# The stage ahead of a selective scan without GpSimd, its softplus units set between the convolution's chunks

## What was changed

- GpSimd does nothing ahead of the scan or in the output stage. VectorE multiplies delta by u as the last step of a softplus unit. The gating of h is left out ahead of the scan; in the output stage h is computed again from the residual (`modulate`), added to the output products (`add_h`), and the sum is multiplied by ga and added to the residual (`add_gated`).
- The normed tiles have eight buffers, over both `ex` buffers; C's rows are staged in the last rows of `duT`.
- VectorE's order is convolutions 0, 1, 2, softplus units 0, 1, convolution 3, units 2 to 7. ScalarE's and TensorE's orders follow it: a chunk's x products, its copies and its transposes of B stand among the units.
- Two PSUM tiles instead of four carry the units' products; the turned products use a third, `ps_t`, alone, and the transposes of B use `ps_d`.
- In the output stage `zs` has two buffers and the next chunk's `skip_u` stands ahead of this chunk's `add_h`.

```diff
@@ ahead of the scan @@
-                    nb = [ex[0][:, p * C:(p + 1) * C] for p in range(TPC)]
-                    c_out = [ex[1][0:NS, p * BANK:(p + 1) * BANK] for p in range(2)]
-                    gated = poly
+                    NBR = 2 * TPC
+                    nb = [ex[p // TPC][:, p % TPC * C:(p % TPC + 1) * C] for p in range(NBR)]
+                    c_out = [duT[0:NS, NT - 2 + p, :] for p in range(2)]
...
-                    ring = [ps_x, ps_i, ps_d, ps_t]
+                    ring = [ps_x, ps_i]
@@ TensorE @@
                         turn_normed(0)
+                        turn_normed(1)
                         pe.wait_ge(s_w, 16 * 3)
-                        for c in range(CH):
-                            in_products(c)
-                            if c + 1 < CH:
-                                turn_normed(c + 1)
+                        in_products(0)
+                        turn_normed(2)
+                        in_products(1)
+                        turn_normed(3)
+                        in_products(2)
                         x_products(0)
-                        x_products(1)
                         turn_b(0)
                         delta_products(0)
+                        in_products(3)
                         delta_products(1)
+                        x_products(1)
+                        turn_b(1)
+                        delta_products(2)
+                        turn_du(0)
                         x_products(2)
...
@@ ScalarE @@
+                        def soften(v):
                             c, m0, x, _, _ = unit(v)
+                            e = ex[v % 2]
...
+                            for j in range(2):
+                                act.wait_ge(s_x, 2 * v + j + 1)
+                                nc.scalar.activation(e[:, j * BANK:(j + 1) * BANK], x[:, j, :], ACT.Abs,
+                                                     bias=chan[:, m0 + j, TAPS + 1:TAPS + 2]).then_inc(s_ab, 1)
+                            act.wait_ge(s_ab, 2 * v + 2)
+                            nc.scalar.activation(e[:], e[:], ACT.Exp, scale=-1.0).then_inc(s_ex, 1)
+                            act.wait_ge(s_ex, v + 1)
+                            for i in range(NQ):
+                                k = v * NQ + i
...
+                                nc.scalar.activation(square[k % 3][:], e[:], ACT.Square, bias=root[:, i:i + 1],
+                                                     scale=LOG1P[i][0]).then_inc(s_sq, 1)
+                                if i == 1 and v >= 2:
+                                    keep_du(v - 2)
+                                if i == 2 and v % 2 == 0 and v < NV - 2:
+                                    keep_x(v // 2 + 1)
+                                    keep_b(v // 2 + 1)
...
+                        keep_normed(1)
                         keep_in(0)
...
+                        keep_normed(2)
+                        keep_in(1)
+                        keep_normed(3)
+                        keep_in(2)
                         silu(0)
+                        keep_x(0)
+                        keep_b(0)
+                        keep_in(3)
                         silu(1)
...
+                        soften(0)
+                        soften(1)
                         silu(2)
...
+                        soften(2)
+                        soften(3)
                         silu(3)
...
+                        for v in range(4, NV):
+                            soften(v)
@@ VectorE @@
-                                if c:
-                                    dve.wait_ge(s_tr, i - TPC + 1)
-                                nc.vector.scalar_tensor_tensor(out=nb[p], in0=h[c % HR][:, p * C:(p + 1) * C],
+                                if i >= NBR:
+                                    dve.wait_ge(s_tr, i - NBR + 1)
+                                nc.vector.scalar_tensor_tensor(out=nb[i % NBR], in0=h[c % HR][:, p * C:(p + 1) * C],
...
                             nc.vector.tensor_tensor(delta, delta, two(poly[:]), ALU.add).then_inc(s_d, 1)
...
+                            dve.wait_ge(s_us[c], 16)
+                            dve.wait_ge(s_d, (v + 1) * (NQ + 1))
+                            nc.vector.tensor_tensor(part, part, delta, ALU.mult).then_inc(s_du, 1)
+
+                        convolve(0)
+                        convolve(1)
+                        convolve(2)
+                        soften(0)
+                        soften(1)
+                        convolve(3)
+                        for v in range(2, NV):
+                            soften(v)
@@ output stage, VectorE (GpSimd's block is gone in both stages) @@
+                        def modulate(c):
+                            if c:
+                                dve.wait_ge(s_x, c * NB)
+                            for p in range(TPC):
+                                i = lo + c * TPC + p
+                                nc.vector.scalar_tensor_tensor(out=h[:, p, :], in0=tile(resid, i),
+                                                               scalar=mean[:, i:i + 1], in1=mod[:, b, CA, :],
+                                                               op0=ALU.subtract, op1=ALU.mult).then_inc(s_cen, 1)
...
+                        def add_h(c):
+                            dve.wait_ge(s_h, (c + 1) * TPC)
+                            if c:
+                                dve.wait_ge(s_r, c)
                             for n in range(NB):
                                 tiles = slice(n * TPB, (n + 1) * TPB)
                                 dve.wait_ge(s_o, c * NB + n + 1)
...
+                                nc.vector.tensor_tensor(og[:, tiles, :], pso[:, tiles, :], h[:, tiles, :],
+                                                        ALU.add).then_inc(s_x, 1)
+
+                        def add_gated(c):
+                            rows = resid[:, (lo + c * TPC) * C:(lo + (c + 1) * TPC) * C]
+                            dve.wait_ge(s_x, (c + 1) * NB)
+                            nc.vector.tensor_tensor(og[:], og[:], mod[:, b, GA, :].unsqueeze(1).to_broadcast([P, TPC, C]),
+                                                    ALU.mult).then_inc(s_og, 1)
+                            dve.wait_ge(s_og, c + 1)
+                            nc.vector.tensor_tensor(rows, rows, og[:].rearrange("p t c -> p (t c)"),
+                                                    ALU.add).then_inc(s_r, 1)
+
+                        modulate(0)
+                        skip_u(0)
+                        gate(0)
                         for c in range(CH):
...
+                            if c + 1 < CH:
+                                skip_u(c + 1)
+                            add_h(c)
+                            if c + 1 < CH:
+                                gate(c + 1)
+                            add_gated(c)
+                            if c + 1 < CH:
+                                modulate(c + 1)
```

More of the change, by code:

```diff
@@ L322, in adaln_mamba_moe @@
                     ps_d = psum(ph, f"ps_d{b}", [P, 2, BANK])
-                    ring = [ps_x, ps_i, ps_d, ps_t]
+                    ring = [ps_x, ps_i]
                     DEEP = len(ring)
                     (s_w, s_bn, s_ve, s_sd, s_v, s_cen, s_h, s_sqn, s_ms, s_rt, s_nb, s_tr, s_cp, s_mm, s_xm, s_zero, s_cv,
-                     s_u, s_dt, s_cm, s_dtc, s_cc, s_x, s_ab, s_ex, s_rl, s_sq, s_d, s_du, s_bt, s_btc, s_tu, s_tuc,
-                     s_g1, s_gt) = (sem(f"c{b}_{n}") for n in
+                     s_u, s_dt, s_cm, s_dtc, s_cc, s_x, s_ab, s_ex, s_rl, s_sq, s_d, s_du, s_bt, s_btc, s_tu, s_tuc) = (sem(f"c{b}_{n}") for n in
                              ("w", "bn", "ve", "sd", "v", "cen", "h", "sqn", "ms", "rt", "nb", "tr", "cp", "mm", "xm",
                               "zero", "cv", "u", "dt", "cm", "dtc", "cc", "x", "ab", "ex", "rl", "sq", "d", "du",
-                              "bt", "btc", "tu", "tuc", "g1", "gt"))
+                              "bt", "btc", "tu", "tuc"))
                     s_us = [sem(f"c{b}_us{c}") for c in range(CH)]
@@ L374, in turn_normed @@
                                     last = nc.tensor.transpose(ps_t[:, i % 2, k * P:(k + 1) * P],
-                                                               nb[p][:, k * P:(k + 1) * P], ident[:])
+                                                               nb[i % NBR][:, k * P:(k + 1) * P], ident[:])
                                 last.then_inc(s_tr, 1)
@@ L391, in x_products @@
                             if c:
-                                pe.wait_ge(s_dtc, c)
+                                pe.wait_ge(s_btc, c)
                             for m in range(ND):
@@ L405, in turn_b @@
                             pe.wait_ge(s_dtc, c + 1)
[L406 to L409, removed]
                             for j in range(TPC):
                                 i = c * TPC + j
-                                last = nc.tensor.transpose(ps_t[:, c % 2, j * P:(j + 1) * P],
```

(127 more changed lines are left out.)

10 lines of the change are left out of this document (removed).

## What the kernel has to compute

```python
h = layernorm(x) * (1 + ca) + sa
xn = rmsnorm(h, norm_w)
xm, z = split(xn @ W_in.T)
u = silu(causal_conv(xm, conv_w, 4 taps) + conv_b)
dt, Bm, Cm = split(u @ W_x.T, [64, 128])
delta = softplus(dt @ W_dt.T + b_dt)
y = selective_scan(u, delta, -exp(A_log), Bm, Cm) + u * Dp
x = x + ga * ((y * silu(z)) @ W_out.T + h)      # the gated output and the gated h
x = x + gb * ffn(layernorm(x) * (1 + cb) + sb)
```

## The kernel as it stood

| What | Value |
|---|---|
| Median of three runs | 4293.27 us |
| The profiled execution's own time | 4293.42 us |
| Its span in the trace | 4291.6 us |
| Stage ahead of the scan, batch 1: first VectorE operation, last softplus operation (L701), first scan operation | 1546.89, 1739.04, 1749.94 us |
| GpSimd u<-u,xd (L720), 16 of them | 37.6 us, 2349 ns each |
| GpSimd resid<-resid,og (L1002), output stage of batch 0, 8 of them | 10.2 us, 1269 ns each |
| Busy share of the span: TensorE, VectorE, ScalarE, GpSimd | 90%, 81%, 66%, 58% |

### Its profile

The page is one execution under the profiler, slowest core; times in us unless marked ns, Lnnn a source line. Parts: engine busy times, 40 slices in busy tenths (PEclk is TensorE's granted clock), DMA queues, the critical chain, the costliest instruction groups (busy, mean ns, idle before and its releaser), DMA issues. The chain is left out here.

```text
span 4291.6 us, 71739 instructions
## 1 busy us (share of the span) xinstructions
PE 3871.7 (90%) x25872; PEld 3187.6 (74%) x25872; DVE 3481.1 (81%) x4361; ACT 2842.7 (66%) x5749; POOL 2474.4 (58%) x662
## 2 busy tenths in 40 slices
PE   4689999999999857799999999998699987989999
PEld 2279999999999732799999999997455555446666
DVE  6789999999999657899999999997577544664443
ACT  2689999999999526899999999996111123123332
POOL 2179999999999521699999999996000000000000
PEclk7789999999999977899999999999799999999999
DMA  2112222222222201122222222222100000010000
GB/s 67 44 49 54 54 58 55 54 56 57 54 54 57 67 19 44 42 57 54 54 58 55 54 55 58 54 54 74 44 1 1 1 11 1 0 39 11 10 10 10
DMA packets 107319, 177.24 MB, mean 41 GB/s; under 512 B 9360, under 2 KB 31504, under 8 KB 107152
## 3 DMA queue, kind: packets, MB, share of 16 engines
q1 hardware_dynamic: 107152, 175.44, 16.1%
HBM read 161.78 MB, written 13.63 MB: 41 GB/s over the span
## 5 line engine op out<-in xcount | busy, mean ns | idle before, releaser
L889 DVE TENSOR_TENSOR_SCAN hst<-dA,hlast,dBu 128x512 f32<-128x512 f32 x2048 | 2431.9, 1260 | 13.0 <-PE dBu L778 9.1
L869 POOL TENSOR_TENSOR hc<-hst,cbc 128x2048 f32<-128x2048 f32 x512 | 2333.5, 4558 | 128.4 <-DVE hst L889 125.1
L831 ACT ACTIVATE dA<-xd,a_neg 128x512 f32<-128x512 f32 x2048 | 1306.3, 711 | 0.0
L778 PE MATMUL dBu<-dg,duT 128*128 128x128 f32 x8192 | 1252.6, 276 | 0.0
L778 PEld LDWEIGHTS dBu<-dg,duT 128*128 128x128 f32 x8192 | 1079.3, 192 | 0.0
L786 PE MATMUL yT<-ident,hc 128*128 128x128 f32 x8192 | 978.8, 273 | 8.4 <-POOL hc L869 8.4
L786 PEld LDWEIGHTS yT<-ident,hc 128*128 128x128 f32 x8192 | 911.7, 141 | 9.3 <-POOL hc L869 9.3
L776 PE MATMUL dBu<-ident,dBT 128*128 128x128 f32 x4096 | 812.4, 280 | 78.7 <-DVE hst L889 51.2
L823 ACT ACTIVATE dBT<-duT,bT 128x512 f32<-128x512 f32 x1024 | 685.0, 717 | 130.6 <-PE dBu L778 129.8
L776 PEld LDWEIGHTS dBu<-ident,dBT 128*128 128x128 f32 x4096 | 490.2, 141 | 177.0 <-DVE hst L889 166.2
L1090 PE MATMUL psq<-wq,n1T 128*128 128x384 f32 x1024 | 348.9, 491 | 6.0 <-DVE q_acc L1245 5.6
(11 more groups left out here) (235 smaller groups left out, 2816.3 us busy)
## 6 DMA issues: line engine op xcount, KB each, us to landing
cbc<-c_dram SPq DMA_DIRECT2D x256, 512.0 KB, 4.9
u_dram<-u SPq DMA_DIRECT2D x8, 1024.0 KB, 4.5
ur<-u_dram SPq DMA_DIRECT2D x8, 1024.0 KB, 6.9
resid<-in_x SPq DMA_DIRECT2D x8, 512.0 KB, 7.5
w<-in_w SPq DMA_DIRECT2D x4, 1024.0 KB, 9.3
out<-resid SPq DMA_DIRECT2D x8, 512.0 KB, 2.9
wq<-in_qkv SPq DMA_DIRECT2D x6, 512.0 KB, 7.6
wmod<-in_wmod SPq DMA_DIRECT2D x1, 1536.0 KB, 6.7
```

What stands on the lines that cost most here:

```text
L778: last = nc.tensor.matmul(dst, duT[:, c * TPC + i, cols], dg[q][:, i - NC, :], start=True, stop=True)
L831: nc.scalar.activation(dA[k % 2][:, m, :], xd[:, m, c * BANK:(c + 1) * BANK], ACT.Exp, scale=a_neg[:, m, n:n + 1]).then_inc(s_dA, 1)
L869: nc.gpsimd.tensor_tensor(hc[w][:], hst[k % HR][:], cbc[r][:, w, :].unsqueeze(1) .to_broadcast([P, ND, BANK]), ALU.mult).then_inc(s_hc, 1)
L889: nc.vector.tensor_tensor_scan(hst[k % HR][:, m, :], dA[q][:, m, :], dBu[f][:, j, :], hlast[:, m, n:n + 1], ALU.mult, ALU.add).then_inc(s_ ...
```

## A guess before measuring

VectorE was taken to set the pace ahead of the scan, TensorE in the output stage. About 21 us per batch, 1 us more, and the output stage made about 23, twice 46 us: 4247 us, 8 in 10 between 4232 and 4268.

## Timing with the edit

Run time went down by 1.4%.

The changed kernel takes 4234.97 us (median of four runs, 4233.63 to 4236.19) beside 4294.36 us for the kernel before on the same chip: a ratio of 0.9861, 95% interval 0.9844 to 0.9878. It is 59.4 us faster; the forecast took 46 us off 4293.3 us, and the time lies inside the range of 4232 to 4268 us.

The account below looks back on a forecast made before the run.

Parts of the forecast that it names:

- GpSimd holds VectorE up: Ahead of the scan: without GpSimd, and with eight normed tiles, the input products begin about 11 us earlier.
- The units start earlier and give part back: Ahead of the scan: first unit some 37 us earlier, 9.5 and some 5 us given back, leaving about 21 us per batch.
- The interleaving gains less than the idle 20.5 us suggest: Ahead of the first softplus unit: VectorE stands idle about as long as before, only earlier; the fourth convolution fills a later gap.
- table loads and copies: Inside the softplus units: four more table loads of 1.28 us and ScalarE's copies of x and B cost some 5 us.
- The units themselves gain nothing: Softplus units: a step falls from 2.33 to about 1.25 us, but VectorE now makes GpSimd's multiply in about 1.2 us.
- The output stage: TensorE is the limit, waiting 5.8 us for VectorE's gating; about 2.6 us saved and 1.2 us given back.
- an earlier skip of u: Output stage: saves about 2.6 us of TensorE's 5.8 us wait for VectorE's gating.
- longer tail on VectorE: End of the output stage: VectorE's longer tail gives 1.2 us back.
- The strongest way to be slower: ScalarE's work slows every unit, modulations lengthen the output stage: 32 us lost against 21 gained per batch, 4315 us; slower 0.05.

## Looking back

### Why the prediction was right in direction and range, and which terms it mis-sized

The kernel went from 4294.4 to 4235.0 us. Of the 58.9 us between the two traces, 44.1 us lie ahead of the scan (20.4 and 23.7 us in the two batches). The main cause is that GpSimd no longer works beside VectorE there: with its multiplication of h by ga and its addition put back as work without use, and all else as changed, that stage took 13.6 and 15.1 us more, 28.6 of the 44.1 us, and the kernel 4266.1 us. The second cause is the new order of TensorE, ScalarE and VectorE: with the old order alone put back from the third chunk on, the stage took 6.6 and 8.3 us more, and the kernel 4251.4 us. The scan and output stages gained another 12.4 us, for the most part by the earlier skip of u.

- **GpSimd holds VectorE up.** Forecast: without GpSimd's gating and with eight normed tiles the input products begin about 11 us earlier. They do, by 10.9 us in batch 0, counted from the stage's first operation (73.18 less 33.93, and 61.75 less 33.40). The cause was put on both parts; it is the gating. With four normed tiles instead of eight the input products started at the same 28.3 us and the kernel took 4236.3 us, 1.3 us more; with the gating back they started 15.3 us later. The trace with the gating back shows the mechanism: a VectorE operation on four numbers per partition lasts 2.31 us instead of 0.17, until GpSimd's 5.28 us product ends, and the four subtractions behind it take 6.2 us more (7.89 in place of 1.67 us) while three GpSimd operations of 2.3 to 2.4 us run. The Trainium skill (SBUF — State Buffer, SBUF: two separate sides) states that the two engines share a pair of ports that is locked for a whole instruction and not divided; these lengths agree.
- **The units start earlier and give part back.** Forecast: the first softplus unit starts 37 us earlier, 9.5 us go back for the convolution placed behind unit 1, some 5 us for table loads and copies, 1 us is gained at the end, about 22 us. These terms add up to 23.5 us, so 1.5 us were lost in the adding. The earlier start has two sources: GpSimd's gating put back alone delayed the first unit by 15.3 us, the old order put back alone by 23.6 us (batch 0). Measured in batch 0: 37.3 us earlier, 9.5 and 9.9 us back, 2.5 us at the end, 20.4 us; in batch 1: 39.4 us earlier, 9.5 and 8.6 us back, 2.5 us at the end, 23.7 us. What the loads and copies cost inside the units was sized 4.9 and 3.6 us too small; that the sum still came to 44.1 us for 44 is in part luck, as the misses offset each other. Unit 4 takes 13.8 us where later ones take 9.0, since ScalarE there does a SiLU between two table loads of 1.28 us and then waits for the x products of the last chunk.
- **The interleaving gains less than the idle 20.5 us suggest.** So it is. With the order of before on all three engines and GpSimd still out, the units began after 30.8 us of idleness, and the new order is worth 14.9 us in the stages of the two batches. Setting the units between VectorE's convolutions is not what brings this: with the fourth convolution ahead of all units the stage was even 3.3 and 2.1 us shorter (the kernel took 4233.0 us). What is left is the order of TensorE and ScalarE, where the x products and copies of later chunks no longer stand ahead of the first unit; the two engines' orders were not tried apart.
- **The units themselves gain nothing.** Right to 0.2 us each (9.03 us with VectorE's product, 8.82 us with GpSimd's). With the product put back on GpSimd the kernel took 4241.7 us; the stage was 1.2 and 2.7 us longer. In batch 1 the wait behind the last unit was 6.34 in place of 3.57 us, so the end gained about 2.5 us where 1 us was forecast.
- **The output stage was the mis-sized term that showed in the total.** Forecast: an earlier skip of u saves about 2.6 us per batch, the longer tail on VectorE costs 1.2 us, 1.4 us gained. Measured in batch 0, from TensorE's first operation in it to the next stage: 83.9 us before, 76.6 us after. In the trace before, TensorE waited for VectorE at two places, in the group of L929 for the skip of u and ahead of the last output products for the gating:

```profile
L929 PE MATMUL psy<-ident,duT 128*128 128x128 f32 x60 | 9.6, 284 | 2.9 <-DVE ur L976 2.9
```
```profile
1534.50 8.73 PE L949 MATMUL pso<-wo,yg 128*128 128x256 f32 x32 [5.82 <-DVE yg L984]
```

  With the skip put late again, TensorE waited 1.44 us twice for VectorE to free the transposed y, two chunks took 3.3 us more, and the wait ahead of the last output products was 2.6 us longer: 5.9 us per batch. The forecast counted the second alone and passed over the first. The longer tail on VectorE is small, as forecast: from the last output product to the next stage's first operation 4.5 us after and 3.7 us before.
- **The clock of the last output products was not in the forecast.** They took 8.73 and 9.94 us before and 7.17 us in both batches of the changed kernel's trace, at a granted clock of 0.82, 0.72 and 1.00, which is 1.6 and 2.8 us of the gain. This cannot be put down to the change: after the same wait of 3.19 us they took 9.96 to 10.23 us in both batches with GpSimd's gating back, with four normed tiles and with the fourth convolution first.

The forecast of 4247 us was 12 us too high. The traces' scan and output stretches gained 12.4 us for the two batches where 2.8 us were counted, which is 9.6 of it. The start, attention and expert stretches are 2.4 us shorter, which no experiment explains; the traces of the six experiments, with the same code there, spread over 2.9 us (1259.7 to 1262.6 us).

The strongest way to be slower did not come: ScalarE's copies and table loads lengthened two units of the eight, not all, and VectorE's four modulations of 3.2 us fit into the output stage, where a chunk takes TensorE 15.5 us.

### What to carry to other kernels

Before counting GpSimd's work as free because it is off the chain, compare the lengths of one VectorE operation with and without GpSimd beside it; a tiny operation that ends only with the GpSimd instruction beside it tells the most. A gap on one engine is not closed by moving that engine's own work into it if another engine's order makes the gap: move what the first consumer waits for to the front, and what it does not need behind it. In a stage that TensorE limits, add up every kind of wait of TensorE in it. A few products behind a wait can take 7.2 or 10.2 us in the same code, so compare stages in the traces before a difference of some microseconds in the whole time is put down to an edit.

### What the runs showed of the hardware that was not expected

The clock of TensorE's last 32 output products of a batch did not follow from the length of the wait ahead of them. After 5.82 us they took 8.73 and 9.94 us in the kernel before (granted clock 0.82 and 0.72), and 10.16 and 8.58 us with the skip of u put late (0.70 and 0.83). After 3.19 us they took 7.17 us at 1.00 in both batches of the changed kernel, but 10.20 and 10.23 us at 0.70 with the fourth convolution first, and 9.97 us at 0.71 in one batch and 7.17 us at 1.00 in the other with all units last. A value between a half and 1 means that part of the products ran at the lower of the two levels (1.2 and 2.4 GHz). The Trainium skill (TensorE: Matmul & The Clock Gate, Part 1) states that the clock falls to half when the engine has been idle; the rows below 1.00 all stand behind a wait and agree, while those at 1.00 show that a wait of 3.19 us does not always bring it.

The hold between VectorE and GpSimd works both ways: GpSimd's first product of h took 5.28 us, begun while VectorE's two-input operations were under way, and the next one 2.34 us, while VectorE's were the ones stretched. It also reaches operations with one tensor input from SBUF: the convolution's first four products, 1.67 us alone, took 3.75 us beside GpSimd's product in a unit.
